# First of two fused transformer layers: zero fill in 32 pieces, expert weights on SyncE's queue, and a written order for the last two batches

## What was changed

The zeros go out in 32 pieces of 8 tiles, up to six in each batch of the loop from p = 0, and none before the loop. SyncE issues the expert weights; the load of `xb` goes ahead of that of the gates. For p = 8 and 9 each engine has a written list of steps in place of the ticks: TensorE and ScalarE take the last batch's normalisation, turning and logits ahead of the down-projection of batch 6; VectorE runs the rest of `place(6)`, then `choose(7)`, then `place(7)`, with `scale_shared` in between; GpSimd scatters in runs of 12, 12, 16 and 8. Cut to its core:

```diff
-    FIRST, MORE = E + S * K // P, S * K // P
+    ZP, ZTICKS = 8, (1, 4, 14, 19, 24, 29)
+    FILLS = m0["tiles"] // ZP
 # SyncE
+            def load_weights():
+                sp.wait_ge(pv_done, U * QB)
+                sp.wait_ge(stored, NST * B)
+                for n in range(E // 8):
+                    for cc in range(CC):
+                        sp.dma_start(mem.w1[:, 8 * n:8 * n + 8, cc, :], w1_d[:, 8 * n:8 * n + 8, cc, :]).then_inc(mem.w_in, 16)
+                for n in range(BUSY):
+                    load_second(n)
+                sp.wait_ge(c_x1, B)
+                for n in range(BUSY, EARLY):
+                    load_second(n)
...
-            for p in (B, B + 1):
-                for t in range(TICKS):
-                    side_work(p, t)
+            side_work(B, 0)
+            load_weights()
+            side_work(B, 14)
+            side_work(B + 1, 0)
+            sp.wait_ge(g_dps, QB * B)
+            for n in range(LATE, E // 8):
+                load_second(n)
+            side_work(B + 1, 14)
 # GpSimd
-                first, count = (0, FIRST) if n == 0 else (FIRST + (n - 1) * MORE, MORE)
-                rows = mem.xs_d[1 + first * P:1 + (first + count) * P, :].rearrange("(p r) c -> p r c", r=count)
-                g.dma_start(rows, zrow[:, :].unsqueeze(1).to_broadcast([P, count, C])).then_inc(zeroed, 16)
+                rows = mem.xs_d[1 + n * ZP * P:1 + (n + 1) * ZP * P, :].rearrange("(p r) c -> p r c", r=ZP)
+                g.dma_start(rows, zrow[:, :].unsqueeze(1).to_broadcast([P, ZP, C])).then_inc(zeroed, 16)
+                zeros[0] += 1
...
-                if t == 27 and 1 <= p < B:
-                    zero(p)
+                if p >= 0 and t in ZTICKS and zeros[0] < FILLS:
+                    zero(zeros[0])
...
-            zero(0)
...
-            for p in range(B + 2):
+            for p in range(B):
                 for t in range(TICKS):
                     side_work(p, t)
+            for t in (8, 10, 15):
+                side_work(B, t)
+            scatter(B - 2, 0, 12)
+            side_work(B, 20)
+            side_work(B, 22)
+            scatter(B - 2, 12, 12)
+            add_shared(B - 2)
+            scatter(B - 1, 0, 16)
+            add_shared(B - 1)
+            scatter(B - 1, 16, 8)
 # ScalarE
             evacuate(U - 1)
-            wait(stored, NST * B)
-            for n in range(BUSY):
-                load_second(n)
-            for n in range(E // 8):
-                load_first(n)
-            for p in (B, B + 1):
-                for t in range(TICKS):
-                    side_work(p, t)
+            for t in (1, 3, 4, 5, 6, 17, 19, 20, 21):
+                side_work(B, t)
+            for t in (1, 3, 4, 5, 6):
+                side_work(B + 1, t)
 # VectorE
             finish(U - 1)
-            for p in (B, B + 1):
-                for _ in side_work(p):
-                    pass
+            settled()
+            placing, choosing = place(B - 2), choose(B - 1)
+            run(placing, 14)
+            wait(c_x1, B)
+            run(statistics(1, xb[:, (B - 1) % 2], c_var))
+            run(placing)
+            for i in range(QB):
+                run(choosing, 8)
+                scale_shared(B - 2, i)
+            run(choosing)
+            placing = place(B - 1)
+            run(placing, 27)
+            for i in range(QB):
+                run(placing, 4)
+                scale_shared(B - 1, i)
+            run(placing)
             list_experts()
 # TensorE
-            for p in (B, B + 1):
-                for t in range(TICKS):
-                    side_work(p, t)
+            for t in (1, 3, 4, 5, 6, 19, 20, 21, 7, 8, 9, 10):
+                side_work(B, t)
+            for t in (1, 3, 4, 5, 6, 7, 8, 9, 10):
+                side_work(B + 1, t)
```

More of the change, by code:

```diff
@@ L401, in layer_zero @@
         base_st = [sem(f"basest{k}") for k in range(2)]
+        w1_d = mem.A["L0_ffn_w1_experts"].rearrange("e (c p) i -> p e c i", p=P)
+        w2_d = mem.A["L0_ffn_w2_experts"].rearrange("e i c -> i e c")
         block = c.enter_context(nc.Block())
@@ L441, in load_x, with load_second @@
                 sp.dma_start(x[:, :, :], rows_of(x_src, a)).then_inc(x_ld, 16)
+            def load_second(n):
+                sp.dma_start(mem.w2[:, 8 * n:8 * n + 8, :], w2_d[:, 8 * n:8 * n + 8, :]).then_inc(mem.w_in, 16)
+            def load_weights():
[9 more added lines that the diff above has]
+                    load_second(n)
             def side_work(p, t):
@@ L445, in side_work @@
                 a, r = projecting(p, t)
+                if t == 12 and 0 <= p and EARLY + p < LATE:
+                    load_second(EARLY + p)
                 if t == 0 and live(z):
@@ L450, in side_work @@
                 if t == 0 and live(b):
+                    if b >= 2:
+                        sp.wait_ge(base_st[b % 2], 16 * (b // 2))
+                    sp.dma_start(xb[:, b % 2], rows_of(x_src, b)).then_inc(xb_ld[b % 2], 16)
                     if b:
@@ L453, in side_work @@
                     sp.dma_start(gates[:, :, :].rearrange("p a n -> p (a n)"), mem.mod_d[0, b, 2 * C:5 * C].partition_broadcast(P)).then_inc(gates_ld, 16)
-                    if b >= 2:
-                        sp.wait_ge(base_st[b % 2], 16 * (b // 2))
-                    sp.dma_start(xb[:, b % 2], rows_of(x_src, b)).then_inc(xb_ld[b % 2], 16)
                 if t == 14 and live(z):
@@ L507, in _ @@
             do = Chain(pool, pown)
+            zeros = [0]
             g.memset(zrow[:, :], 0.0).then_inc(cleared, 1)
@@ L524, in root, with scatter, add_shared @@
                 g.tensor_scalar(nmr[:, which], nmr[:, which], -1.0, None, ALU.mult).then_inc(out, 1)
+            def scatter(z, first, count):
+                if first == 0:
+                    pool.wait_ge(d_listed, z + 1)
+                    pool.wait_ge(c_hrow, 2 * z + 2)
+                    pool.wait_ge(zeroed, 16 * (2 + zeros[0]))
+                for n in range(first, first + count):
+                    g.indirect_dma_start(out=mem.xs_d[0:SLOTS[0] + 1, :],
+                                         out_offset=bass.IndirectOffsetOnAxis(ap=mem.gidx[:, z * QB + n // K, n % K:n % K + 1], axis=0),
+                                         in_=hb[:, z % 2, n // K, :], in_offset=None,
+                                         bounds_check=SLOTS[0], oob_is_err=False).then_inc(sent[z % 2], 16)
+            def add_shared(z):
+                pool.wait_ge(g_gated, QB * z + QB)
+                TT(xb[:, z % 2], xb[:, z % 2], gated[:, :, :], ALU.add).then_inc(base_ok, 1)
             def side_work(p, t):
@@ L528, in side_work @@
                 a, r = projecting(p, t)
[L529 to L538, removed]
+                if live(z) and p < B and 11 <= t < 11 + QB * K // 2:
+                    scatter(z, 2 * (t - 11), 2)
                 if live(a):
@@ L551, in side_work @@
                         TT(parts[0:q, m, 2, :], rest[0:q, m, :], parts[0:q, m, 1, :], ALU.subtract).then_inc(a_p2, 1)
-                if live(z) and t == 12:
-                    pool.wait_ge(g_gated, QB * z + QB)
-                    TT(xb[:, z % 2], xb[:, z % 2], gated[:, :, :], ALU.add).then_inc(base_ok, 1)
+                if live(z) and p < B and t == 12:
+                    add_shared(z)
                 if live(b):
@@ L612, in _ @@
             wait = s_.wait_ge
[L613 to L621, removed]
             def evacuate(u):
@@ L968, in list_experts, with scale_shared, run @@
                 V.tensor_copy(eid_i[:, :], word[:, :]).then_inc(eid_ok, 1)
+            def scale_shared(z, i):
+                wait(g_dps, QB * z + i + 1)
+                wait(g_ld, 16 * (z + 1))
+                if z:
+                    wait(base_ok, z)
+                TT(gated[:, i, :], misc[:, 0:C], gate5[:, :], ALU.mult).then_inc(g_gated, 1)
+            def run(work, steps=None):
+                for _ in work if steps is None else range(steps):
+                    if steps is not None:
+                        next(work, None)
+                    settled()
             def side_work(p, begin_at=0):
@@ L999, in side_work @@
                         if live(z) and 7 <= t < 11 and q == 2:
[L1000 to L1005, removed]
+                            scale_shared(z, t - 7)
                         if t >= 22:
```

## The program it belongs to

```python
h = _layernorm(x) * (1 + ca) + sa
x = x + ga * _L0_attn_ref(h, ...)       # 16 heads of 16, 4 key/value groups, causal softmax
h = _layernorm(x) * (1 + cb) + sb
x = x + gb * _L0_ffn_ref(h, ...)
# _L0_ffn_ref: shared = relu2(h @ up) @ down
#   route_w: sigmoid scores, best 4 of 8 groups, best 6 of 64 experts, weights scaled to 2.5
#   routed = sum over the experts of route_w * (relu2(h @ w1[e]) @ w2[e])
```

## Baseline

| What | Value |
|---|---|
| time, median of 3 | 2869.27 us |
| profiled execution: time, span | 2865.97 us, 2864.1 us |
| PE, DVE, ACT, POOL busy | 70%, 64%, 45%, 40% of the span |
| software DMA queue (GpSimd) | 107.56 MB |
| zero writes to `xs_d` | 1 of 11264.0 KB, issued at 81.85 us; 7 of 3072.0 KB |
| PE busy in 144 to 720 us | 459.76 us of 576 |
| 860 to 880 us: PE, ACT, DMA share | 1.83 us, 0.00 us, 1.11 |
| 880 to 900 us: PE, ACT, DMA share | 5.58 us, 1.90 us, 1.02 |
| first expert tile read (L1253) | 1020.79 us |

### One profiled run, no edit

The page is one execution under the profiler, slowest core; times in us unless marked ns, Lnnn a source line. Parts: engine busy times, 40 slices in busy tenths (PEclk is TensorE's granted clock), DMA queues, the critical chain, the costliest instruction groups (busy, mean ns, idle before and its releaser), DMA issues. The chain is left out here.

```text
span 2864.1 us, 41538 instructions
## 1 busy us (share of the span) xinstructions
PE 2010.3 (70%) x12156; PEld 980.4 (34%) x12157; DVE 1841.8 (64%) x4102; ACT 1289.8 (45%) x2828; POOL 1153.9 (40%) x1176
## 2 busy tenths in 40 slices
PE   3177787778772369996247788888888888873680
PEld 1044444444331258885102222222222222221350
DVE  3155777777773535554256889898978787853464
ACT  0045454435340135663116665666666666650130
POOL 1112345544452510002544353837474734325580
PEclk7588998899886689998558999998989899985795
DMA  3633443444427256775364331323232212100687
GB/s 101 216 92 117 130 153 127 131 133 146 137 73 227 88 162 216 219 217 169 92 213 130 85 86 57 117 59 92 63 86 69 79 42 57 42 22 9 148 181 254
DMA packets 352204, 346.42 MB, mean 121 GB/s; under 512 B 92972, under 2 KB 321443, under 8 KB 352026
## 3 DMA queue, kind: packets, MB, share of 16 engines
q1 hardware_dynamic: 271786, 215.19, 25.2%
q0 software_dynamic: 42880, 107.56, 12.4%
q10 hardware_dynamic: 37360, 21.52, 2.7%
HBM read 176.64 MB, written 182.50 MB: 125 GB/s over the span
## 5 line engine op out<-in xcount | busy, mean ns | idle before, releaser
L1853 DVE TENSOR_REDUCE negmax_l<-side_l 128x1 f32<-128x512 f32 x1024 | 672.9, 681 | 188.6 <-PE side_l L2100 186.4
L1811 ACT ACTIVATE pt_l<-st_l 128x512 f32<-128x512 f32 x1024 | 551.9, 595 | 317.8 <-PE st_l L2112 312.4
L2100 PE MATMUL side_l<-ks_l,qs_l 48*128 48x512 bf16 x1024 | 360.1, 418 | 86.0 <-DVE negmax_l L1853 70.7
L2112 PE MATMUL st_l<-qs_l,ks_l 51*128 51x512 bf16 x1024 | 342.8, 413 | 73.7 <-DMA qs_l<-mparts_l 64.9
L763 DVE TENSOR_REDUCE negmax_l<-side_l 128x1 f32<-128x384 f32 (+3 forms) x512 | 241.1, 483 | 211.3 <-PE side_l L1069 207.7
L718 ACT ACTIVATE wall<-st_l 128x256 f32<-128x256 f32 (+3 forms) x512 | 200.6, 434 | 247.5 <-PE st_l L1082 229.5
L2120 PE MATMUL pv_l<-pt_l,vb_l 128*32 128x512 f32 x2048 | 298.6, 657 | 12.1 <-ACT oT_l L1721 10.5
L1068 PE MATMUL side_l<-wall 96*128 96x384 bf16 (+3 forms) x512 | 167.6, 330 | 126.5 <-DVE negmax_l L763 68.2
L535 POOL DMA_INDIRECT xs_d<-hb_l,gidx x192 | 194.7, 1014 | 151.8 <-DVE gidx L918 95.5
L1602 POOL DMA_INDIRECT yk_l<-ys_d,gidx x192 | 188.9, 984 | 45.1 <-issue 40.2
L2100 PEld LDWEIGHTS side_l<-ks_l,qs_l 48*128 48x128 bf16 x1024 | 75.6, 96 | 374.6 <-DVE negmax_l L1853 247.3
(11 more groups left out here) (357 smaller groups left out, 4056.8 us busy)
## 6 DMA issues: line engine op xcount, KB each, us to landing
xin_e<-xs_d SPq DMA_DIRECT2D x64, 512.0 KB, 4.3
ys_d<-y_e SPq DMA_DIRECT2D x64, 512.0 KB, 3.2
xs_d<-zrow_l POOLq DMA_DIRECT2D x7, 3072.0 KB
wall<-q_stack SPq DMA_DIRECT2D x32, 384.0 KB
qs_l<-q_stack SPq DMA_DIRECT2D x128, 96.0 KB
xs_d<-zrow_l POOLq DMA_DIRECT2D x1, 11264.0 KB
acc_d<-hb_l POOLq DMA_DIRECT2D x2, 4608.0 KB, 34.4
wall<-in_L_ffn_w_experts ACTq DMA_DIRECT2D x8, 1024.0 KB, 5.6
```

What stands on the lines that cost most here:

```text
L1811: act(pt[:, s % 2, ORDER[o], :], st[:, (g * 4 + o) % 3, :], ACT.Exp, scale=scale).then_inc(exp_done, 1)
L1853: V.tensor_reduce(negmax[:, u % 2, max_col(j), s:s + 1], side[:, n % 3, :], axis=AX.X, op=ALU.max, negate=True).then_inc(items, 1)
L2100: mm(side[:, n % 3, :], qs[k][r:r + RD, h, s * P:(s + 1) * P], ks[k][r:r + RD, :], start=True, stop=True).then_inc(mx_done, 1)
L2112: mm(st[:, n % 3, :], ks[k][r:r + KR, s * P:(s + 1) * P], qs[k][r:r + KR, h, :], start=True, stop=True).then_inc(st_done, 1)
```

## Expected

Run-in and tail were taken as bound by order and transfers, the loop by VectorE and TensorE alternating; -31 - 62 + 8 = -85 us gave 2784 us, range 2766 to 2818.

## Timing with the edit

Change in run time: -2.7%.

The changed kernel takes 2791.52 us (median of 4 runs, 2789.43 to 2797.97) against 2869.36 us before: a ratio of 0.9734, 95% interval 0.9716 to 0.9752; the two medians lie 77.8 us apart.

What follows compares the result with a forecast made beforehand.

Steps and rivals of the forecast that it cites:

- The run-in: Before the attention loop: with all zeros moved into the loop, stores land about 3 us after issue; about -31 us.
- The tail: Last two batches, after the attention loop: weights on SyncE's queue and the written order end the scatters near 952; -62 us.
- The chain: In the tail: ranks at 864.35, last normalisation near 878, slot list at 918, 24 scatters of 1.27 us ending near 952.
- the split: Of the tail's 62 us, 28 come from ScalarE no longer issuing expert weights while the rank counts wait.
- The loop: Attention loop between run-in and tail: takes 11 MB more in zeros, its DMA under half busy; charged +8 us.
- The feared outcome: In the loop, 32 pieces each delay maximum-row transfers 3.1 us, 99 us; scatter contention 10 more; about 2885 us; slower: chance 0.04.

## Afterwards

### Why the prediction was right, and which terms were off

**The main cause of the 78 us** is the tail of the last two batches, which fell from 167.4 to 110.0 us: 57.4 us. The written order gave about 30 of them, the weights' move to SyncE's queue 15 to 26, according to whether zeros are still written at the same moment. The zeros moved out of the run-in gave 32.7 us there and cost 21.9 us in the loop. Built up step by step from the kernel before, in medians of whole executions: 2868.29 us before, 2825.00 us with the written order, 2809.36 us with the weights on SyncE's queue as well, 2791.52 us with the zeros in pieces as well, that is 43, 16 and 18 us. These steps are rougher than the stages, since executions of one kernel lie up to 15 us apart; and the first also holds smaller edits inside the loop, which was 7.4 us shorter there (717.56 against 724.92). Taken away last, the order was worth 28 us (2819.68 us with the ticks put back alone) and the queue 13 us (2804.36 us with the weights given back to ScalarE alone).

**The run-in (forecast -31, measured -32.7 us).** The prediction read that the first load waited for small stores that shared the DMA engines with 11 MB of zeros, and that the stores alone would land about 3 us after their issue. The load now leaves 2.7 us behind the issue, and with the old zeros put back alone it left at 128.07 us again. Right.

**The tail (forecast -62, measured -57.4 us).** The prediction put the last batch's normalisation 14 us behind the first batch's rank counts, its list of slots 54 us and the end of the scatters 88 us behind them; measured were 13.6, 56.1 and 92 us. The chain was right. So was the split, for the kernel that the prediction looked at: it put 28 us down to ScalarE, which issued expert weights while the ranks waited, and so 34 to the order. With the order written, and the weights still issued by ScalarE beside the last 3 MB of zeros, the tail took 137.0 us (-30.4); with the weights on SyncE's queue as well, 111.1 us (-25.9). Cutting the zeros into pieces then took off only 1.1 us. From the last scatter's issue to the end of the tail there is an idle gap that differs from kernel to kernel by up to 8.7 us; without it the three steps are 32.2, 26.1 and 0.0 us.

What the prediction did not see is that the queue's worth hangs on the zeros. With the weights given back to ScalarE in the changed kernel the tail grew by 15.3 us only (125.3 against 110.0). In the kernel before, the last 3 MB of zeros had been issued at the same moment as the weights; beside them the first 8 MB took 34.3 us to issue on ScalarE (with the order written) and 35.7 us on SyncE, and 27.3 us on either without them. So the pieces and the queue take off partly the same time, and what each is worth depends on which comes first. That the issue took 39.4 us in the kernel before, 5 us more than beside the same zeros with the order written, is not explained.

**The loop (forecast +8, measured +17.3 us): the mis-sized term.** The prediction charged 11 MB more of zeros at 8 us because the loop's DMA is under half busy on average; its rows bounded the price only between nothing and 34 us (11 times 3.1), and the 8 was a guess. With the old zeros put back alone the loop took 720.3 us against 742.2, so the pieces cost 21.9 us, and the rest of the change gives 4.6 back. The average share said nothing of where a piece falls: three of them left together 0.13 us ahead of the stores of a projected batch, with the maximum rows that TensorE needs next queued behind those stores on SyncE. TensorE's waits for these rows grew from 20.6 to 43.1 us, one of them 16.4 us, and the first unit came 9.6 us late. The six units in which such stores meet pieces (ten of the 32) took 26.1 us longer than with the old zeros, and the other 26 units were not longer. With the pieces moved behind the scatters the waits fell to 19.2 us and those six units lost all of the 26.1 us, so the place against the stores is shown as the cause there. But the other units, which now held 31 pieces, took 16.7 us longer than with the old zeros, and the loop came to 735.3 us; by what path the pieces hold those units was not found. The kernel with the moved pieces was no faster in its median (2792.26 us, of 2783.14 to 2798.53; its stages are those of the fastest execution), so these 7 us show in the loop and not in the time.

The feared outcome, each piece holding the loop for its whole transfer (99 us) and a slower kernel, did not come: 21.9 us are 0.7 us per piece.

Summed by stage, -85 us were forecast and -76.1 measured between the two profiled executions: the loop missed by 9.3 us and the tail by 4.6, the run-in by 1.7 the other way, and 3.3 us were gained behind the tail, where nothing was forecast. The terms came close one by one; no large errors cancelled.

The Trainium skill, in DMA: Bandwidth & Descriptors, section Issuing engines are not separate DMA queues, says that transfers started by any engine run on the same DMA engines and interleave, and that starting them on several engines at once saves only the time to initiate them, which is usually small. The traces agree that transfers from different engines share the DMA engines (the weights' issue stretched from 27.3 to 35.7 us on SyncE beside zeros from GpSimd), but here the issue that ScalarE was spared is 27 us, not a small time.

### What to carry to other kernels

Look at what an engine issues, not only at what it computes: here sixteen loads of 512 KB in a row held ScalarE for 27 us, and 39 in the kernel before, and the queue of an engine that computes nothing took that off the chain. Before two such changes are added up, ask whether both take off the same wait. Where two items pass through a chain one behind the other, as the last two batches do here, write the order by hand so that the second item's first steps go ahead of the first item's last. When a bulk write is cut into pieces, place each by what it will share the DMA engines with, and remember that an engine with nothing to wait for issues several ticks' pieces at once.

### What was not expected of the hardware

**Issue at the pace of the transfers.** Sixteen weight loads of 512 KB took 27.35 us to issue on SyncE and 27.32 us on ScalarE: 8.39 MB at 307 GB/s. The issuing engine did nothing else in that time. On SyncE one load took 0.38 us to issue at the least and 1.74 us in the median, and landed 7.3 us after its issue (median), so about four were under way at a time (an estimate, 7.3/1.74). A few large loads do not hold the engine: two of 1 MB, issued at 918.18 us, took 1.00 us to issue and 8.1 us to land.

**VectorE held by GpSimd.** Timeline of the changed kernel, the same VectorE operation twice, and GpSimd's operations beside the first:

```profile
835.13 0.98 POOL L560 DMA_INDIRECT xs_d<-hb_l,gidx  x1 [0.30 <-issue]
...
835.48 3.07 DVE L846 TENSOR_TENSOR mid_l<-hi_l 128x32 f32<-128x32 f32 x1
...
836.11 2.38 POOL L610 TENSOR_TENSOR hb_l<-hb_l,gates_l 128x1024 f32<-128x1024 f32 x1
...
878.19 0.19 DVE L846 TENSOR_TENSOR mid_l<-hi_l 128x32 f32<-128x32 f32 x1
```

An operation of 0.19 us took 3.07 us and ended 0.06 us behind GpSimd's (838.55 and 838.49). The Trainium skill, in SBUF — State Buffer, section Who interferes with whom, says that a VectorE instruction with two SBUF inputs and a GpSimd instruction that reads SBUF contend for a shared port and one waits for the other; the trace agrees as far as the two ends go. The start does not fit as recorded: VectorE's operation began 0.63 us ahead of GpSimd's, while GpSimd was issuing a scatter (and at 878.19 us it took 0.19 us although GpSimd was issuing one too). GpSimd's recorded times are rough, so this is left open.

**A gap between the stages.** From the end of the last scatter's issue to the table load passed 7.0 us in the changed kernel, 6.0 before, 4.0 with the order by ticks put back, and 12.0 and 12.7 in the two kernels with the zeros at other ticks, whose instructions there are those of the changed kernel. It makes 5 of the 8 us by which the tail with the zeros behind the scatters was longer than the changed kernel's; its cause was not looked for.
